# Filling the key and query stack of two attention layers in two blocks of twelve transfers

## The chip, the core and the metric

The kernel runs on one core of a Trainium2 chip. The core has five engines that run their own instruction streams and meet at semaphores: TensorE (matrix products and transposes), VectorE, ScalarE, GpSimd, and SyncE (SP), which here issues every transfer. Sixteen DMA engines move the data. The metric is the device time of one execution in microseconds; the kernel before took 3661.12 us, the median of three runs (3658.45 to 3663.63).

## The reference

Four graph layers run one after the other on 32 graphs of 256 nodes with 384 features, in float32; after each comes a residual and a layer norm. Layers 1, 2 and 4 are attention with twelve heads of 32 features under a bias or mask from the adjacency matrix; layer 3 is another kind of layer and is not touched here.

```python
x = _layernorm(x + _L0_gnn_ref(x, adj, ...), axis=-1)   # layer 1: masked attention, biases on q, k, v
x = _layernorm(x + _L1_gnn_ref(x, adj, ...), axis=-1)   # layer 2
x = _layernorm(x + _L2_gnn_ref(x, adj, ...), axis=-1)   # layer 3: two steps of another kind
x = _layernorm(x + _L3_gnn_ref(x, adj, adj, ...), axis=-1)  # layer 4

# layer 2 (layer 4 has the bias doubled)
q = (x @ Wq.T).reshape(B, N, NUM_HEADS, HEAD)
k = (x @ Wk.T).reshape(B, N, NUM_HEADS, HEAD)
v = (x @ Wv.T + bv).reshape(B, N, NUM_HEADS, HEAD)
a = jnp.einsum('bnhd,bmhd->bhnm', q, k) * SCALE + encoding_bias[:, None, :, :]
a = jax.nn.softmax(a, axis=-1)
o = jnp.einsum('bhnm,bmhd->bnhd', a, v).reshape(B, N, HIDDEN)
return o @ Wo.T + bo
```

## The kernel before

Layer numbers in the code run from 0 to 3, so layers 2 and 4 of this text are `L.n` 1 and 3, the two with `L.proj` true; layer 1 is `L.n` 0. Each graph passes through an attention layer in "halves". A half is twelve steps `s`, one for each head of the current graph, and beside them it does other work for the graphs around it: the keys, queries and values of the next graph, the transposes of x of the graph after next, and the end of the graph before. Two halves, for even and odd graphs, form the body of a hardware loop (`halves`).

**Products in three parts.** To reach float32 accuracy every operand is split into a high part and a low part, and a product is the sum high x high + high x low + low x high. For projections `parts3` does it as three times three matmuls into one bank (L750). For the scores of a head the three products are stacked instead: a head has 32 features, so three of them fit on 96 of the 128 rows, and one matmul does them all (L815). `kq_stack` holds this: three row blocks `r`, four head columns `j`, key or query.

**How the stack is filled.** Keys and queries come out of the projections in three chunks each, `kq_parts`, with part 0 the high keys, 1 the low keys, 2 the high queries, 3 the low queries. The order of the projections in a half is key chunks 0, 1, 2 (steps 1 to 3), query chunks 0, 1, 2 (steps 4 to 6), values and transposes after these (`USES_AT`). ScalarE writes the high part of a chunk (L1043, in layer 1 L1040), then VectorE the low part (L1201) and raises `proj_free`. SP waits for `proj_free` and then moves partitions 32j to 32j+31 of a part into row block `r` of the stack, for each j (L561). Each of these transfers adds 16 to the semaphore `stacked[j]`. The table `STACKS` says after how many chunks which transfers go. In layer 1 there are two entries, keys after three chunks and queries after six, twelve transfers each. In layers 2 and 4 there is one entry, after six chunks: twelve transfers that carry keys and queries together.

**Who waits for the stack.** TensorE waits for `stacked[j]` before the first head of column j, and the first of these, head 0 of the next graph, stands in the last step of a half (`head_ahead`). It waits for the full count, keys and queries. ScalarE waits for all four `stacked[j]` of a graph before it writes key chunk 0 of the next one, since the transfers read what it is about to overwrite.

**SP's order.** In one half SP does, in this order and without leaving it: wait for `kept`, `edge_ready` and `x_full` and issue the load of x and of the adjacency for the graph after next (L494, L498; only if there is such a graph); fill the stack of the next graph; wait for `y_ready` and store the output of the graph before last (L509). `kept` is raised by GpSimd when it has copied x, with the output bias added, to `res` (L646), which frees x for the load. GpSimd does this at its step 4. In layers 2 and 4 GpSimd also folds every head's shifted scores (L687 and L692), which VectorE has written (L1248), and the copy stands behind the folds of the steps before it.

Of the kernel before, what the change touches and what calls it, by code (L numbers as in the profile page):

```python
# [22 lines left out]
KC = D // P  # L23
# [50 lines left out]
TURNS = len(TURNED_CHUNKS)  # L74
KQ, KEY, QUERY = slice(0, 2), 0, 1
STACKS = {False: ((KC, ((0, KEY, 0), (1, KEY, 0), (2, KEY, 1))), (2 * KC, ((0, QUERY, 2), (1, QUERY, 3), (2, QUERY, 2)))),
          True: ((2 * KC, ((0, KQ, slice(0, 3, 2)), (1, KQ, slice(0, 4, 3)), (2, KQ, slice(1, 3)))),)}

# [1426 lines left out]
```

## Time and profile before

| | |
|---|---|
| time, median of three runs | 3661.12 us |
| the profiled execution, its own time | 3664.51 us |
| its span | 3662.8 us |
| mean granted clock of TensorE | 0.983 |
| busy: TensorE, VectorE, ScalarE, GpSimd | 96%, 80%, 66%, 53% |
| DMA engines, share of their time on transfers | 40.4% |
| layer 1 | from 0 to about 790 us |
| layer 2 | from about 790 to 1690 us |
| layer 3 | from about 1690 to 2790 us |
| layer 4 | from about 2790 us to the end |

In the rows below, times are microseconds from the start of the span. A row of the order of time gives start, duration, engine, source line, operation, output and input, and how many instructions were merged into the row. What stands in brackets at the end is how long the engine stood idle before it, and what it was released by. SPq is SP's queue, where the duration is that of issuing a transfer, not of moving the data. PEclk is the clock that TensorE was granted as a share of its full speed. The ends of the layers in the table are read from the order of time on SP.

### The profile page before, as it was taken

The page shows a single profiled execution, that of the slowest core. Times are in us where ns is not written, and L with a number is a line of the kernel's source. Part 1 is how long each engine was busy: PE and PEld are TensorE (multiplying, and loading weights), DVE is VectorE, ACT ScalarE, POOL GpSimd, SP SyncE. Part 2 cuts the span into 40 slices and gives each one's busy share as a digit, 9 for nine tenths or more (in the row PEclk, how much of TensorE's full clock was granted, in tenths as well). Part 3 has the DMA queues.
Part 4 walks back from the last instruction along what each step waited for, and adds up shares of the span by engine and source line. Part 5 has one row for each costly group of instructions (what it writes and reads, how often), then busy time and mean ns, then how long its engine had stood idle before and what let it go on. Part 6 is the DMA issues. An engine that isn't in the chain of part 4 may idle for free. (4 is left out here: it accounts for less than half of the span.)

```text
span 3662.8 us, 100581 instructions
## 1 busy us (share of the span) xinstructions
PE 3507.7 (96%) x26752; PEld 3126.7 (85%) x26752; DVE 2945.5 (80%) x10104; ACT 2404.0 (66%) x7672; POOL 1941.7 (53%) x2700
## 2 busy tenths in 40 slices
PE   7999999969999999996999999999996999999998
PEld 6888888858888888885988888989886888989996
DVE  5888888867887878785888888888895788888887
ACT  6888888858888888882322222323224888888886
POOL 2222222226776767672545444545453676767775
PEclk9999999989999999997999999999998999999999
DMA  5555555545455555542011001101103464646563
GB/s 154 145 149 149 149 149 150 147 119 139 116 141 121 137 125 130 132 110 93 26 35 33 30 31 35 33 25 35 35 23 83 113 143 118 144 120 143 121 142 81
DMA packets 204177, 376.00 MB, mean 103 GB/s; under 512 B 31664, under 2 KB 138416, under 8 KB 203952
## 3 DMA queue, kind: packets, MB, share of 16 engines
q1 hardware_dynamic: 203952, 373.81, 40.4%
q14 instruction: 183, 1.50, 0.1%
q8 instruction: 42, 0.69, 0.1%
HBM read 96.87 MB, written 50.33 MB: 40 GB/s over the span
## 5 line engine op out<-in xcount | busy, mean ns | idle before, releaser
L1056 ACT ACTIVATE L_probs<-L_shifted,L_negmax 128x256 f32<-128x256 f32 x2304 | 1150.7, 506 | 90.5 <-DVE L_negmax L1248 82.6
L1248 DVE CUSTOM_DVE_ANT_0 L_shifted<-scores,L_edge 128x256 f32<-128x256 f32 x2304 | 877.0, 420 | 383.6 <-PE scores L815 265.5
L687 POOL TENSOR_TENSOR L_fold<-L_shifted 128x256 f32<-128x256 f32 x768 | 606.8, 790 | 410.3 <-DVE L_negmax L1248 340.5
L838 PE MATMUL probsT<-ident,L_probs 128*128 128x128 f32 x4608 | 698.0, 274 | 9.0 <-ACT L_pT L1069 4.6
L718 POOL TENSOR_TENSOR L_hp<-L_hp,L_rows 128x384 f32<-128x384 f32 x384 | 408.9, 1072 | 440.5 <-ACT L_hp L1107 438.9
L1069 ACT ACTIVATE L_pT<-probsT 128x512 f32<-128x512 f32 x960 | 563.4, 587 | 23.8 <-PE probsT L838 23.7
L838 PEld LDWEIGHTS probsT<-ident,L_probs 128*128 128x128 f32 x4608 | 534.6, 141 | 19.5 <-ACT L_probs L1056 8.2
L815 PE MATMUL scores<-L_kq_stack 96*128 96x256 f32 x2304 | 504.8, 301 | 15.8 <-DMA L_kq_stack<-L_kq_parts 10.7
L750 PE MATMUL proj<-L_w_hi,L_xT_odd 128*128 128x384 f32 x1728 | 489.4, 348 | 0.7 <-ACT L_hp L1107 0.6
L1107 ACT ACTIVATE L_hp<-proj 128x384 f32<-128x384 f32 x384 | 189.0, 493 | 456.6 <-PE proj L750 456.4
L750 PE MATMUL proj<-L_w_hi,L_xT 128*128 128x384 f32 x1728 | 487.1, 347 | 0.6 <-DVE L_v L1220 0.4
L1056 ACT ACTIVATION_READ_ACCUMULATOR L_probs<-L_shifted,L_negmax 128x1 f32 x2304 | 452.4, 196 | 0.0
L815 PEld LDWEIGHTS scores<-L_kq_stack 96*128 96x128 f32 x2304 | 361.7, 191 | 64.5 <-DVE L_negmax L1248 49.2
L692 POOL TENSOR_TENSOR L_folded<-L_fold 128x128 f32<-128x128 f32 x768 | 358.4, 467 | 108.7 <-DVE L_absmax L1261 3.0
L750 PE MATMUL proj<-L_xT_odd,L_w_hi 128*128 128x256 f32 x1728 | 345.0, 296 | 8.1 <-DVE L_kq_parts L1201 6.3
L750 PE MATMUL proj<-L_xT,L_w_hi 128*128 128x256 f32 x1728 | 347.7, 297 | 5.1 <-DVE L_xT L1201 3.1
L750 PEld LDWEIGHTS proj<-L_w_hi,L_xT_odd 128*128 128x128 f32 x1728 | 315.4, 188 | 27.1 <-issue 18.9
L750 PEld LDWEIGHTS proj<-L_w_hi,L_xT 128*128 128x128 f32 x1728 | 315.0, 188 | 24.0 <-issue 18.5
L871 PE MATMUL att<-L_pT,L_v 128*32 128x256 f32 x4608 | 310.1, 387 | 1.0 <-ACT L_pT L1069 0.8
L750 PEld LDWEIGHTS proj<-L_xT_odd,L_w_hi 128*128 128x128 f32 x1728 | 267.5, 190 | 31.4 <-issue 18.5
L750 PEld LDWEIGHTS proj<-L_xT,L_w_hi 128*128 128x128 f32 x1728 | 270.9, 193 | 26.8 <-issue 21.1
L750 PE MATMUL proj<-L_w_lo,L_xT_odd 128*128 128x384 f32 x864 | 289.7, 335 | 0.0
(117 smaller groups left out, 7197.7 us busy)
## 6 DMA issues: line engine op xcount, KB each, us to landing
L_kq_stack<-L_kq_parts SPq DMA_DIRECT2D x768, 192.0 KB, 4.0
L_kq_stack<-L_kq_parts SPq DMA_DIRECT2D x768, 96.0 KB, 2.2
x_after<-y SPq DMA_DIRECT2D x96, 384.0 KB, 2.7
x_tiles<-x_after SPq DMA_DIRECT2D x96, 384.0 KB, 3.2
adj_tiles<-adj SPq DMA_DIRECT2D x128, 256.0 KB, 3.4
x_tiles<-x SPq DMA_DIRECT2D x32, 384.0 KB, 3.1
out<-y SPq DMA_DIRECT2D x32, 384.0 KB, 4.3
stage<-L_gnn_Wk SPq DMA_DIRECT2D x3, 576.0 KB, 7.9
```

The lines of the kernel that those rows point to most:

```text
L687: g_.tensor_tensor(L.fold[:], L.shifted[:, h % NSH, :, 0:N // 2], L.shifted[:, h % NSH, :, N // 2:N], ALU.add).then_inc(fold_half.h, 1)
L692: g_.tensor_tensor(L.folded[:, h % FOLDS, :, :], L.fold[:, :, 0:FOLDED], L.fold[:, :, FOLDED:2 * FOLDED], ALU.add).then_inc(fold_done.h, 1)
L718: g_.tensor_tensor(hp, hp, L.rows[:, this[0], m, :], ALU.add).then_inc(hp_ready.h, 1)
L750: mm = t_.matmul(ps, lhsT(a, c), rhs(b, c), start=n == 0, stop=n == len(terms) - 1)
L815: mm = t_.matmul(sc_ps[h % 2][:, N * q:N * q + N], L.kq_stack[:, b, j, 1, c, P * q:P * q + P], L.kq_stack[:, b, j, 0, c, :], start=True, s ...
L838: mm = t_.transpose(pt_ps[h % 2][:, N * kt + P * q:N * kt + P * q + P], L.probs[:, h % NPB, q, P * kt:P * kt + P], ident[:])
L871: mm = t_.matmul(ps[HD * k:HD * k + HD, 0:N], L.v[:, QT * nb + kt, HD * hh:HD * hh + HD], L.pT[:, (H * nb + hh) % NPT, kt, :], start=kt == ...
L1056: ins = a_.activation(L.probs[:, s % NPB, q, :], L.shifted[:, s % NSH, q, :], ACT.Exp, scale=-1.0, bias=L.row_of(L.negmax, b, s, q), accum ...
L1069: a_.activation(L.pT[:, (H * (n % GP) + h) % NPT, :, :].rearrange("p k n -> p (k n)"), pt_ps[h % 2][:], ACT.Copy).then_inc(pt_act.h, 1)
L1107: a_.activation(L.hp[:, m, QT * (u % 2) + q, :], proj_ps[k % 2][:, 0:D], ACT.Copy).then_inc(proj_act.h, 1)
L1248: ins = v_.tensor_tensor_reduce(L.shifted[:, h % NSH, q, :], sc_ps[h % 2][:, N * q:N * q + N], L.edge[:, QT * (n % GP) + q, :], 1.0, FMAX, ...
```

## The change

The single entry for layers 2 and 4 is replaced by the two entries that layer 1 has. Everything else in the file is the same; the count that a full stack adds to `stacked[j]` follows from the length of the table (L420, L811) and becomes 96 in place of 48.

```diff
@@ -74,7 +74,7 @@
 KQ, KEY, QUERY = slice(0, 2), 0, 1
 STACKS = {False: ((KC, ((0, KEY, 0), (1, KEY, 0), (2, KEY, 1))), (2 * KC, ((0, QUERY, 2), (1, QUERY, 3), (2, QUERY, 2)))),
-          True: ((2 * KC, ((0, KQ, slice(0, 3, 2)), (1, KQ, slice(0, 4, 3)), (2, KQ, slice(1, 3)))),)}
+          True: ((KC, ((0, KEY, 0), (1, KEY, 0), (2, KEY, 1))), (2 * KC, ((0, QUERY, 2), (1, QUERY, 3), (2, QUERY, 2))))}
```

An entry is the number of chunks that must be done (KC is 3) and three moves: row block, key or query, part. One half of layer 2 on SP, in the loop, before the change, from the adjacency load to the store (the rows without a tile are register work and waits):

```order
L498 DMA adj_tiles<-adj 128x2x256
L118 ISA
L561 DMA L_kq_stack<-L_kq_parts 32x2x768 [waits proj_free]
L561 DMA L_kq_stack<-L_kq_parts 32x2x768
L561 DMA L_kq_stack<-L_kq_parts 32x1536
L561 DMA L_kq_stack<-L_kq_parts 32x2x768 x2
L561 DMA L_kq_stack<-L_kq_parts 32x1536
L561 DMA L_kq_stack<-L_kq_parts 32x2x768 x2
L561 DMA L_kq_stack<-L_kq_parts 32x1536
L561 DMA L_kq_stack<-L_kq_parts 32x2x768 x2
L561 DMA L_kq_stack<-L_kq_parts 32x1536
L509 ISA [waits y_ready]
```

Three transfers are one head column here, each with keys and queries, and all twelve stand behind one wait. The same half on SP after the change, from the load of x to the store:

```order
L494 ISA [waits x_full]
L494 DMA x_tiles<-x_after 128x2x384
L498 ISA
L498 DMA adj_tiles<-adj 128x2x256
L118 ISA
L561 DMA L_kq_stack<-L_kq_parts 32x768 [waits proj_free]
L561 DMA L_kq_stack<-L_kq_parts 32x768 x11
L118 REGISTER_ALU
L561 DMA L_kq_stack<-L_kq_parts 32x768 [waits proj_free]
L561 DMA L_kq_stack<-L_kq_parts 32x768 x11
L509 ISA [waits y_ready]
L509 DMA x_after<-y 128x2x384
```

There are now 24 transfers of half the size in two blocks of twelve, each with its own wait: the first block is the keys of all four head columns, the second the queries of all four. The queries of the first head column have moved from the first three transfers to the thirteenth to fifteenth. The load still stands ahead of both blocks, and TensorE, VectorE, ScalarE and GpSimd have the same rows as before.

## Rows read from the trace of the kernel before

**Rows 1.** Busy time of each engine in one stretch of layer 4.
```profile
core 0: us, PE busy (x) PEld busy (x) DVE busy (x) ACT busy (x) POOL busy (x), PEclk, DMA share, GB/s
2830.00:3618.00 788.00, 785.34 (x6703) 706.35 (x6702) 636.35 (x2356) 672.99 (x2183) 559.11 (x877) 1.00 0.55 130
```

**Rows 2.** Who waited for the stack's transfers: engine, line, us in all, times.
```profile
  ACT L_kq_parts L1043: 139.7, 47
...
  PE scores L815: 10.7, 9
```

**Rows 3.** SP's own waits: who waited for whom, us, times, longest.
```profile
SPq L119 <- POOL res L646: 878.9, 89, 13.6
```

**Rows 4.** Order of time on SP in layer 4, one half and the next load.
```profile
3215.99 0.39 SPq L494 DMA_DIRECT2D x_tiles<-x_after  x1
...
3218.32 10.13 SPq L561 DMA_DIRECT2D L_kq_stack<-L_kq_parts  x12
...
3242.27 0.40 SPq L494 DMA_DIRECT2D x_tiles<-x_after  x1
```

**Rows 5.** First scores on TensorE: of layer 2, and of that half.
```profile
808.37 0.74 PE L815 MATMUL scores<-L_kq_stack 96*128 96x256 f32 x4 [1.30 <-DMA L_kq_stack<-L_kq_parts]
...
3223.43 0.49 PE L815 MATMUL scores<-L_kq_stack 96*128 96x256 f32 x2
```

**Rows 6.** GpSimd ahead of the second load: fold and copy of the residual.
```profile
3238.47 0.74 POOL L687 TENSOR_TENSOR L_fold<-L_shifted 128x256 f32<-128x256 f32 x1 [2.10 <-DVE L_negmax L1248]
...
3239.78 2.00 POOL L646 TENSOR_TENSOR res<-x_tiles,L_o_bias 128x384 f32<-128x384 f32 x2
```

**Rows 7.** Third key and query chunks on VectorE, then ScalarE's wait for the stack.
```profile
799.76 0.42 DVE L1201 TENSOR_TENSOR L_kq_parts<-proj,L_kq_parts 128x256 fp32r<-128x256 f32 x1 [1.43 <-ACT L_kq_parts L1043]
...
803.10 0.42 DVE L1201 TENSOR_TENSOR L_kq_parts<-proj,L_kq_parts 128x256 fp32r<-128x256 f32 x1 [0.65 <-ACT L_kq_parts L1043]
...
3212.05 0.42 DVE L1201 TENSOR_TENSOR L_kq_parts<-proj,L_kq_parts 128x256 fp32r<-128x256 f32 x1
...
3217.81 0.42 DVE L1201 TENSOR_TENSOR L_kq_parts<-proj,L_kq_parts 128x256 fp32r<-128x256 f32 x1
...
3232.18 0.39 ACT L1043 ACTIVATE L_kq_parts<-proj 128x256 fp32r<-128x256 f32 x1 [3.04 <-DMA L_kq_stack<-L_kq_parts]
```

**Rows 8.** Order of time on SP in layer 1: runs of 24, and one load.
```profile
26.74 16.14 SPq L561 DMA_DIRECT2D L_kq_stack<-L_kq_parts  x24
...
120.60 15.99 SPq L561 DMA_DIRECT2D L_kq_stack<-L_kq_parts  x24
...
417.36 0.39 SPq L494 DMA_DIRECT2D x_tiles<-x  x1
...
418.49 15.21 SPq L561 DMA_DIRECT2D L_kq_stack<-L_kq_parts  x24
```

**Rows 9.** The page's DMA issues: count, KB each, us from issue to landing.
```profile
L_kq_stack<-L_kq_parts SPq DMA_DIRECT2D x768, 192.0 KB, 4.0
L_kq_stack<-L_kq_parts SPq DMA_DIRECT2D x768, 96.0 KB, 2.2
```

**Rows 10.** TensorE: first scores in layer 1, then two waits in layers 2, 4.
```profile
37.83 1.17 PE L815 MATMUL scores<-L_kq_stack 96*128 96x256 f32 x4 [4.22 <-DMA L_kq_stack<-L_kq_parts]
...
132.58 0.50 PE L815 MATMUL scores<-L_kq_stack 96*128 96x256 f32 x2 [0.72 <-DMA L_kq_stack<-L_kq_parts]
...
429.88 0.49 PE L815 MATMUL scores<-L_kq_stack 96*128 96x256 f32 x2
...
817.71 0.50 PE L750 MATMUL proj<-L_xT_odd,L_w_hi 128*128 128x256 f32 x2 [3.18 <-DVE L_kq_parts L1201]
...
2818.25 0.50 PE L750 MATMUL proj<-L_xT_odd,L_w_hi 128*128 128x256 f32 x2 [3.08 <-DVE L_kq_parts L1201]
```

**Rows 11.** Busy time and granted clock behind those waits.
```profile
38.00:44.00 6.00, 5.46 (x25) 5.16 (x26) 3.35 (x17) 2.11 (x8) 0.00 (x0) 0.50 0.56 134
...
818.00:825.00 7.00, 7.00 (x64) 6.83 (x67) 5.08 (x21) 7.00 (x27) 5.37 (x8) 1.00 0.00 0
...
2820.00:2823.00 3.00, 3.00 (x16) 3.00 (x15) 1.37 (x6) 3.00 (x11) 2.23 (x4) 0.50 0.04 8
```

## The prediction

> **What bounds the kernel now.** I read the busy times of the stretch of layer 4 first, then the waits for the stack and SP's own waits, and last the order of time on SP, TensorE and the engines between them.
>
> TensorE is busy 785.34 of 788 us inside layer 4, at a granted clock of 1.00, with VectorE and ScalarE at 81 and 85% [rows 1]. So any wait of TensorE there is time added one for one, and a wait of another engine is free unless it reaches TensorE. ScalarE waits 139.7 us in 47 cases for the stack's transfers before it may overwrite the keys and queries (L1043); TensorE waits for the same transfers for only 10.7 us in the whole kernel [rows 2]. The first is what a quicker stack could remove, the second is what matters.
>
> One half of layer 4 in order of time, called H below: SP starts the load of the graph after next at 3215.99, starts the twelve stack transfers at 3218.32 and is 10.13 us at them; TensorE's first scores from that stack begin at 3223.43, with no wait before them; SP's next load starts at 3242.27 [rows 4, 5]. From load to load is 26.28 us: 7.44 from the load to the first scores, 18.84 from there to the next load. The other halves of layers 2 and 4 repeat this pattern.
>
> What holds the load is not a transfer: SP waits 878.9 us in all, 89 times, for GpSimd's copy of the residual (L646) [rows 3]. In H's next half that copy runs from 3239.78 to 3241.78, behind GpSimd's fold of a head at 3238.47, which had waited 2.10 us for VectorE [rows 6]. So the chain is TensorE's scores, VectorE's shift, GpSimd's fold and copy, SP's load.
>
> **The change part by part.** The bytes stay. Twelve transfers of 192 KB become 24 of 96 KB, and SP may issue the key half once the third key chunk is split (VectorE's L1201 at 3212.05 for this stack) instead of after the third query chunk (3217.81) [rows 7]. On the other engines no instruction moves.
>
> *The early start.* SP reaches the stack only behind the load, and the load starts at 3215.99, 3.5 us past the third key chunk's end at 3212.47 [rows 4, 7]. So the keys can't go there. They go when the load is issued: in layer 1, where SP has this very order, the run begins 1.13 us after the load began (417.36 to 418.49) [rows 8]. In H that is 3217.12, only 1.2 us before the 3218.32 of now. Of the 5.8 us between the two chunks 1.2 are won.
>
> *The issue.* Layer 1's runs of 24 take 15.21 and 15.99 us, 0.63 and 0.67 each, against 10.13 for the twelve, 0.84 each [rows 4, 8]: half the bytes save a quarter of the issue. Since 12 keys take 7.6 us, the queries are split before SP gets to them, so the second wait costs nothing and the 24 go without a gap. The landing of one falls from 4.0 to 2.2 us [rows 9].
>
> *What is first needed.* The scores of head 0 want the semaphore of the first of four head columns, with its three key and its three query transfers. Now these are transfers 1 to 3 of 12. After the change they are 1 to 3 and 13 to 15 of 24: all twelve key transfers stand ahead of the three queries that TensorE wants. From issue and landing that is 14 x 0.63 + 2.2 = 11.0 us after the run's start. Layer 1 shows it measured: there the scores begin 11.39 us after the run's start without a wait (418.49 to 429.88), and in two cases where TensorE did wait for the transfers 11.09 and 11.98 us (26.74 to 37.83, 120.60 to 132.58) [rows 8, 10]. I take 11.6, ends 11.1 and 12.0. Now, in H, the scores begin 5.11 us after the run's start.
>
> *Term 1, the wait of TensorE.* From load to first scores becomes 1.13 + 11.6 = 12.73 us in place of 7.44: TensorE stands 5.3 us (4.8 to 5.7). Queued behind it is all of its work for head 0 and on, and through the scores VectorE, ScalarE and GpSimd. Does the next half win it back? The 18.84 us from first scores to the next load are TensorE at full load, then VectorE's shift, fold and copy [rows 1, 6]. Nothing there gets shorter because TensorE stood before it, so the next load is late by the same 5.3 us, and the half grows from 26.28 to 31.6 us. This comes once for every half that issues a load, graphs 1 to 30: 30 in each of two layers, 60 x 5.3 = 318 us (288 to 342). Graph 31 has no load ahead of its stack, so its keys do go early: nothing lost.
>
> *Term 2, the first graph of a layer.* No load stands ahead. The run starts when the third key chunk is split, at 800.18, 3.34 us before the third query chunk (799.76 and 803.10) [rows 7]; 11.6 us later is 811.8, in place of the first scores at 808.37 [rows 5]. 3.4 us, twice: 7.
>
> *Term 3, the clock.* A wait of 5.3 us is long enough for TensorE's clock to matter. In layer 1 the wait of 4.22 us before 37.83 is followed by a granted clock of 0.50, that is 1.2 GHz, from 38 to 44. Of two waits of 3.1 to 3.2 us, the one before 2818.25 (3.08) is followed by a stretch at 0.50, the one before 817.71 (3.18) is not: 1.00, 2.4 GHz, from 818 to 825 [rows 10, 11]. TensorE's busy time in the rows at 0.50 is 5.46 and 3.00 us, and half of it is the price: 2.7, 1.5 and for the third 0, mean 1.4. The wait to come is longer than all three and nearest to the 4.22, so I take 2.1, between mean and nearest (0 to 3.0): 62 x 2.1 = 130 us (0 to 186). It falls into the stretch in which TensorE is the bound, so nothing hides it.
> The Trainium skill (TensorE: Matmul & The Clock Gate, Part 1) speaks against so large a term: for modelling, it puts the ramp penalty under 1% of a typical kernel's span. By that the term is at most 37 us and the time 4023, which is taken up in rival A. The row from 38 to 44 agrees with the same part of the page that the array runs at half its clock after it stood.
>
> *ScalarE's waits.* The last of 24 lands 23 x 0.63 + 2.2 = 16.7 us after the run's start, 5.1 after the delayed first scores. ScalarE comes to that wait at 3229.14 in H (its 3232.18 less 3.04), 5.7 us after the scores [rows 5, 7]. So the waits of about 3 us should all but vanish. That is worth nothing, since TensorE did not wait for them. The store behind the run goes 3 to 4 us later and nobody waits for it.
>
> **Sum.** The profiled execution took 3664.5 us (span 3662.8), 3.4 over the median of 3661.1. 3664.5 + 318 + 7 + 130 = 4119.5, on the median's basis 4116; I say 4115.
>
> **Rivals.**
> A. The wait without the clock: TensorE keeps 1.00 in most halves, as after the 3.18 us wait. 3661 + 325 = 3986 (3956 to 4010). For it: one of three. Against it: both others, all shorter than what comes. By the page's 1% the time would be 4023.
> B. The load comes sooner after the first scores. The fold waited 2.10 us for VectorE; if VectorE, having stood as well, is 1.6 us less behind, the wait of TensorE is 3.7 us and with the clock's 1.8 for so short a wait 60 x 3.7 + 7 + 62 x 1.8 = 341 gives 4002. Against it: VectorE gets its work from TensorE in that stretch, whatever came before.
> C. Not slower. The copy of the residual is done before the third key chunk is split, so the keys go 5.8 us before the run's start of now and the queries follow as soon as they are split. The third query then lands 3 x 0.63 + 2.2 = 4.1 us after 3218.3, ahead of the scores at 3223.43, and TensorE loses its waits of 10.7 us and as much again behind ScalarE's: 3640. It decides at 3212.5: the load must start before that. It starts 3.5 us after, so this has little.
> D. The split only uses SP's slack (same time). Against it: from the run's start to the scores there are 5.1 us, and the need is 11.
>
> **Numbers.** Forecast 0.60; A 0.20; B 0.12; C 0.03; D 0.03; the rest, 0.02, is slower by more. The range takes in A, B and the forecast with most of the clock's bounds: 3940 to 4215; its own range is 4050 to 4200. A change of this kernel within 0.2% can't be told from none. Slower 0.94, within 0.03, faster 0.03.
>
> **What would show it.** On SP in layers 2 and 4: runs of 24 of 15 to 16 us that start 1.1 us after the load. On TensorE: waits of the scores (L815) for the stack of 4.8 to 5.7 us, about 60, some 320 us in sum. Halves of 31 to 34 us from load to load. A granted clock clearly under 1.00 in both layers, at 0.50 right behind those waits. ScalarE's waits at L1043 near zero. It is wrong if runs start well before the load, if the first scores come less than 10 us after the run's start, or if the load follows the first scores by less than 18 us; term 3 is wrong if the clock stays at 1.00.

## The result

The changed kernel takes 4071.36 us (median of 4 runs, 4070.41 to 4072.66) against 3662.38 us before: a ratio of 1.1118 with a 95% interval of 1.1101 to 1.1136. It is 409 us slower. The forecast was 4115 us, with a range of 3940 to 4215.

The page of the changed kernel: busy time and share of the span, then the granted clock of TensorE in 40 slices, then the only kind of stack transfer that is left.

```profile
span 4070.9 us, 101469 instructions
...
PE 3643.9 (90%) x26752; PEld 3211.4 (79%) x26752; DVE 2940.4 (72%) x10104; ACT 2434.1 (60%) x7672; POOL 1945.6 (48%) x2700
...
PEclk9999999899999999997999999999988999999999
...
L_kq_stack<-L_kq_parts SPq DMA_DIRECT2D x2304, 96.0 KB, 2.2
```

The count of TensorE's instructions is the one of before, yet its busy time has grown, and its share of the span has fallen from 96% to 90%. The first says that the same work ran slower, the second that it waited. The stretch of layer 4 that answers to [rows 1] shows both at once, with the columns of that group:

```profile
3080.00:4020.00 940.00, 810.17 (x6342) 708.37 (x6343) 601.15 (x2228) 648.19 (x2056) 529.66 (x829) 0.91 0.39 103
```

TensorE is busy 810.17 of 940 us where it was busy 785.34 of 788, at 0.91 of its full clock in place of 1.00. Who waited for the stack's transfers, as in [rows 2]:

```profile
  PE scores L815: 294.7, 69
...
  ACT L_kq_parts L1043: 3.4, 2
```

The two engines have changed places: TensorE waited 10.7 us and now waits 294.7, ScalarE waited 139.7 us at L1043 and now 3.4. One half of layer 4 in order of time on SP, which answers to [rows 4], with TensorE's first scores from that run, as in [rows 5]:

```profile
3222.76 0.38 SPq L494 DMA_DIRECT2D x_tiles<-x_after  x1
...
3223.89 15.18 SPq L561 DMA_DIRECT2D L_kq_stack<-L_kq_parts  x24
...
3255.79 0.38 SPq L494 DMA_DIRECT2D x_tiles<-x_after  x1
...
3235.01 0.79 PE L815 MATMUL scores<-L_kq_stack 96*128 96x256 f32 x2 [4.65 <-DMA L_kq_stack<-L_kq_parts]
```

The keys and queries go as one run of 24 without a gap, 1.13 us behind the start of the load. TensorE's scores begin 11.12 us after the run's start, after a wait of 4.65 us. From load to load are 33.03 us in place of 26.28. And the clock in and behind that wait:

```profile
3231.00:3233.00 2.00, 0.00 (x0) 0.00 (x0) 0.00 (x0) 1.12 (x5) 1.48 (x3) 1.00 0.65 152
3235.00:3240.00 5.00, 5.00 (x29) 3.40 (x30) 2.35 (x10) 1.96 (x6) 1.20 (x2) 0.50 0.65 156
3242.00:3263.00 21.00, 21.00 (x181) 19.32 (x179) 17.22 (x63) 16.86 (x54) 13.81 (x21) 1.00 0.26 69
```

TensorE stands, is granted 0.50 (1.2 GHz) for the first five microseconds of its work, and has 1.00 (2.4 GHz) again for the rest of the half. The trace shows a stretch at 0.50 beside the first scores in all 60 halves that issue a load, after waits of 3.6 to 6.1 us; TensorE is busy for 4.8 us of it on average.

So the 409 us divide thus, with means over all these halves. From the load to the first scores are 12.35 us in place of 7.44: 4.9 us, 60 times, 295 us. From the first scores to the next load are 20.63 us in place of 18.78: 1.85 us, 60 times, 111 us. The first graph of layer 2 waits 5.38 us in place of 1.30, that of layer 4 4.21 in place of 1.34: together 7. The sum is 413.

### The profile page after: what moved, and what is told of

It is laid out like the page before. It is cut to its first block and busy times, and to the rows that moved or that the text cites. A ratio compares the mean times of both kernels' runs of the same rounds, so it can differ in the third digit from the quotient of the medians.

```text
span 4070.9 us, 101469 instructions
## 1 busy us (share of the span) xinstructions
PE 3643.9 (90%) x26752; PEld 3211.4 (79%) x26752; DVE 2940.4 (72%) x10104; ACT 2434.1 (60%) x7672; POOL 1945.6 (48%) x2700
## 5 line engine op out<-in xcount | busy, mean ns | idle before, releaser
L815 PE MATMUL scores<-L_kq_stack 96*128 96x256 f32 x2304 | 534.7, 315 | 298.2 <-DMA L_kq_stack<-L_kq_parts 294.7
L838 PE MATMUL probsT<-ident,L_probs 128*128 128x128 f32 x4608 | 743.3, 286 | 8.5 <-ACT L_pT L1069 4.2
L815 PEld LDWEIGHTS scores<-L_kq_stack 96*128 96x128 f32 x2304 | 383.5, 202 | 380.8 <-issue 324.3
L838 PEld LDWEIGHTS probsT<-ident,L_probs 128*128 128x128 f32 x4608 | 568.9, 148 | 18.7 <-issue 8.4
L871 PE MATMUL att<-L_pT,L_v 128*32 128x256 f32 x4608 | 359.9, 437 | 1.0 <-ACT L_pT L1069 0.8
L750 PE MATMUL proj<-L_w_lo,L_xT 128*128 128x384 f32 x864 | 289.6, 335 | 0.0
```

Source lines behind the costliest of these rows:

```text
L750: mm = t_.matmul(ps, lhsT(a, c), rhs(b, c), start=n == 0, stop=n == len(terms) - 1)
L815: mm = t_.matmul(sc_ps[h % 2][:, N * q:N * q + N], L.kq_stack[:, b, j, 1, c, P * q:P * q + P], L.kq_stack[:, b, j, 0, c, :], start=True, s ...
L838: mm = t_.transpose(pt_ps[h % 2][:, N * kt + P * q:N * kt + P * q + P], L.probs[:, h % NPB, q, P * kt:P * kt + P], ident[:])
L871: mm = t_.matmul(ps[HD * k:HD * k + HD, 0:N], L.v[:, QT * nb + kt, HD * hh:HD * hh + HD], L.pT[:, (H * nb + hh) % NPT, kt, :], start=kt == ...
```

## The experiments

My theory: TensorE waits because column 0's queries have become transfers 13 to 15 of a run that cannot start before the load, and what the halves lose beyond the wait is the clock behind it. Its rivals: the mere number of transfers; an early start that is worth more, or nothing; something other than the clock between the first scores and the next load. All runs below are compared with the kernel before on the same chip (3661 to 3663 us).

### 24 transfers, column by column

```diff
-          True: ((KC, (keys)), (2 * KC, (queries)))
+          True: ((2 * KC, (*keys, *queries)),)
```

(`keys` and `queries` stand for the three moves of each entry; the count that a full stack adds stays 96.)

> 24 transfers of 96 KB as in the changed kernel, but behind one wait (third query chunk) and column by column: the three keys and three queries of head column 0 are transfers 1 to 6. My theory (the place of column 0's queries in the run sets TensorE's wait): column 0 has landed 5 x 0.63 + 2.2 = 5.4 us after the run's start, TensorE needs it at 5.1, so its waits at the first scores fall from 4.6 us to about 0.3. The last transfer lands 16.7 us after the run's start, so ScalarE waits about 6 us for it and TensorE's third key projection about 1.4 us behind that: 60 x 1.7 = 102 us, 3763 us, granted clock near 0.98. Rival (the number of transfers does it, whatever their order): as the changed kernel or worse, 4071 us and more.

Measured: 3856.38 us (ratio 1.0533, 1.0516 to 1.0551), 215 us below the changed kernel. This run also gives up the early start of the keys; the next one, which gives it up too and differs from this one in the order alone, takes 299 us more. TensorE's waits at the scores are all but gone (13.5 us in the whole kernel), and the rival that the order does not matter falls. But 195 us stay where 102 were expected. ScalarE's waits for the stack (us in all, times), TensorE's for the key and query chunks (us in all, times, longest), and then one half: ScalarE, TensorE, and the busy times of the half in the columns of [rows 1]:

```profile
  ACT L_kq_parts L1043: 336.1, 62
...
PE proj L750 <- DVE L_kq_parts L1201: 108.4, 120, 5.6
```

```profile
3207.90 0.38 ACT L1043 ACTIVATE L_kq_parts<-proj 128x256 fp32r<-128x256 f32 x1 [5.72 <-DMA L_kq_stack<-L_kq_parts]
...
3208.80 0.50 PE L750 MATMUL proj<-L_xT_odd,L_w_hi 128*128 128x256 f32 x2 [1.20 <-DVE L_kq_parts L1201]
...
3211.05 0.50 PE L750 MATMUL proj<-L_xT_odd,L_w_hi 128*128 128x256 f32 x2 [0.24 <-DVE L_kq_parts L1201]
...
3213.57 0.87 PE L896 MATMUL att<-ident,L_rz_wide 128*128 128x128 f32 x6 [0.49 <-DVE L_rz_wide L1306]
...
3188.93:3217.98 29.05, 27.02 (x225) 23.47 (x223) 21.23 (x79) 22.36 (x74) 18.44 (x30) 1.00 0.45 117
```

ScalarE now waits 5.72 us for the last of the 24 before it may overwrite the keys. Waits of 3 us there cost TensorE next to nothing before the change; this one does, not only at the third key projection, as I had written, but at two more places behind it, because VectorE gets its work late as well. Halves of this run are 29.0 us from load to load (3188.93 to 3217.98), 2.8 more than the half in [rows 4]. The three rows show 1.9 us of that as waits. Another 0.7 is recorded as longer busy time of TensorE, 27.02 us where the half in [rows 4] has 26.28, at a granted clock of 1.00 and with the same work; these runs do not show why. So the number of transfers has a price of its own, through the reuse of the keys' buffer. In the changed kernel it does not show, since TensorE's own wait comes first and is the longer one.

### Keys and queries both behind the third query chunk

```diff
-          True: ((KC, (keys)), (2 * KC, (queries)))
+          True: ((2 * KC, (keys)), (2 * KC, (queries)))
```

> As the changed kernel, but the key block too waits for the third query chunk, so the early start is given up and the order kept. My theory: the early start wins only 1.2 us a half, since the load holds the keys; without it the time is 4071 + 60 x 1.2 = 4143 us (4130 to 4160), with waits of TensorE at the first scores of 5.8 us in place of 4.6. Rival (the early start wins the whole distance between the two chunks, 5.8 us): 4071 + 350 = 4420 us. Rival (the early start is worth nothing): 4071.

Measured: 4155.02 us (ratio 1.1349, 1.1331 to 1.1368), 84 us above the changed kernel. TensorE's wait in one half with a load, then its wait for the last graph of layer 2 in this run and in the changed kernel:

```profile
3215.22 0.79 PE L815 MATMUL scores<-L_kq_stack 96*128 96x256 f32 x2 [5.75 <-DMA L_kq_stack<-L_kq_parts]
...
1856.20 0.79 PE L815 MATMUL scores<-L_kq_stack 96*128 96x256 f32 x2 [6.03 <-DMA L_kq_stack<-L_kq_parts]
...
1820.42 0.50 PE L815 MATMUL scores<-L_kq_stack 96*128 96x256 f32 x2 [0.35 <-DMA L_kq_stack<-L_kq_parts]
```

Where a load stands ahead, the early block is worth 1.1 us of the 5.8 between the two chunks (5.75 less 4.65; the waits of the 60 halves differ by 66 us in all). For the last graph of a layer no load stands ahead, and there it is worth 5.7 us (6.03 less 0.35; 5.6 in layer 4), nearly the whole distance. That is the step of the prediction on the early start, shown by itself: it is the load that takes the gain away. These two graphs and the two first ones make up the other 17 us of the 84.

### The wait filled with work

```diff
+                    if h == 0 and L.proj and fill:
+                        pe.wait_ge(sc_read.h, sc_read.at(g, h + 1 - 2))
+                        for _ in range(FILL):
+                            t_.matmul(sc_ps[h % 2][:, 0:N], L.w_hi[:, 0, 0, 0:P], L.w_hi[:, 0, 0, 0:N], start=True, stop=True)
                     if c == 0:
                         pe.wait_ge(stacked[j].h, ...)
```

> The changed kernel with 36 extra matmuls of 128x256 on TensorE (some 4.2 us) just ahead of its wait for the stack, in each half that has a load, into the bank of the coming scores; their result is overwritten by the scores. They fill a wait of 4.6 us with work. My theory (about 2 us a half is the price of the clock at 1.2 GHz behind the wait): the granted clock goes back to about 0.98, the time falls by 60 x 2.0 = 120 us to about 3951 us (3940 to 3975), though TensorE has 2160 instructions more. Rival (the time from the first scores to the next load is longer for another reason): no change, 4071 us, or more by what the extra work overruns.

Measured: 3940.37 us (ratio 1.0761, 1.0743 to 1.0779). With 2160 matmuls more the kernel is 131 us faster than the changed one. The same stretch of layer 4 and one half's scores:

```profile
3000.00:3900.00 900.00, 889.61 (x7528) 809.18 (x7527) 614.59 (x2287) 662.81 (x2109) 542.83 (x849) 1.00 0.42 110
```

```profile
3186.91 0.51 PE L820 MATMUL scores<-L_kq_stack 96*128 96x256 f32 x2 [0.30 <-DMA L_kq_stack<-L_kq_parts]
```

The granted clock is 1.00 and the halves are 30.7 to 31.0 us (from load to load at 3174.56, 3205.52 and 3236.19). So the 131 us are the clock, and what is left over the kernel before, 279 us, is the lateness of the first scores less something that is won back. From the load to the first scores are 12.30 us on average, against 7.44 before: 292 us over 60 halves, and 6 to 7 for the first graphs, which are not filled. But from the first scores to the next load are 18.42 us, where the kernel before has 18.78: 0.36 us a half, some 21 us in all, are won back, and why is not shown. The changed kernel's 20.63 us has to be held against this 18.42: 2.2 us a half, 60 times, is 133 us for the clock, which agrees with the 131, and not the 111 of the first division.

### Half the filling

The same with `FILL = 18`.

> The changed kernel with 18 extra matmuls (some 2.1 us of work) ahead of TensorE's wait instead of 36, so that it stands about 2.5 us in place of 4.6. My theory (the clock falls behind long waits only; those of 3.1 to 3.2 us in the kernel before were followed by a lower clock twice in three): the clock falls in few halves, the time is near that of the filled one, 3950 us (3940 to 3990). Rival (any wait of this kind brings the clock down, or the lost time was never the clock's): 4071 us.

Measured: 3968.91 us (ratio 1.0817, 1.0798 to 1.0836; its runs spread wider than the others, 3954.63 to 3977.45). Most of the clock's price is gone, but not all: 29 us are left over the full filling. In the trace, which is of the slowest of the four runs, 23 of the 60 halves have a stretch at 0.50 beside the first scores. Two halves in a row on TensorE, and the clock behind each:

```profile
3213.65 0.80 PE L820 MATMUL scores<-L_kq_stack 96*128 96x256 f32 x2 [2.37 <-DMA L_kq_stack<-L_kq_parts]
...
3246.03 0.51 PE L820 MATMUL scores<-L_kq_stack 96*128 96x256 f32 x2 [2.36 <-DMA L_kq_stack<-L_kq_parts]
```

```profile
3214.00:3217.00 3.00, 3.00 (x22) 1.50 (x21) 1.91 (x7) 0.60 (x1) 0.99 (x2) 0.50 0.65 157
3247.00:3252.00 5.00, 5.00 (x44) 4.42 (x45) 3.53 (x17) 4.03 (x12) 2.59 (x5) 1.00 0.70 183
```

Two waits of equal length, one followed by half the clock and one not. That fits [rows 10, 11], where 3.08 us was followed by it and 3.18 was not; those two rows are one in two, and not the two in three that I had written. What decides between them these runs do not show.

### The load between keys and queries

```diff
-    load(i, b + GP)      # then the keys, then the queries
+    keys, then load(i, b + GP), then queries
```

> As the changed kernel, but SP issues the keys, then the load of x and adjacency, then the queries. My theory (SP's order holds the keys): the keys go at the third key chunk, 15.0 us after the first scores, and take 7.6 us; the load follows 4.2 us later than now, its data come after 3.2 us, and now TensorE waits for x at its transposes (L764) instead, 3.7 us a half, while the queries have landed in time for the scores. 60 x 3.7 = 222: 3883 us without the clock's price, up to 4000 with it. TensorE's waits for the stack near zero. Rival (the load's place is no matter, only the number of transfers): 4071 us with the waits at the scores as before.

Measured: 4017.22 us (ratio 1.0967, 1.0949 to 1.0985). The waits at the scores are all but gone (19.0 us in all), and a new one has taken their place:

```profile
PE proj L774 <- DMA x_tiles<-x_after: 254.2, 61, 7.6
```

```profile
3199.27 0.66 PE L774 MATMUL proj<-ident,x_tiles 128*128 128x128 f32 x4 [3.98 <-DMA x_tiles<-x_after]
```

(L774 is L764 of the other kernels, the transposes of x.) TensorE waits 3.98 us for x where I had worked out 3.7, and the clock falls behind it: the profiled run's mean granted clock is 0.948. The time is 17 us above the top of what I had written, with the mechanism as written. All twelve keys can't go ahead of the load without x being late: both have a reader close behind.

### Six keys first, the columns in pairs

```diff
-    load; keys 0-3; queries 0-3
+    keys 0, 1; load; queries 0, 1; keys 2, 3; queries 2, 3
```

> 24 transfers in another order in layers 2 and 4: keys of head columns 0 and 1 behind the third key chunk (6), then the load, then queries of columns 0 and 1 behind the third query chunk (6), then keys and queries of columns 2 and 3 (12). My theory: six keys take 3.8 us from 3212.5 and are out when the load may go (3216.0, at most 0.3 us late, x needed 3.7 us later and landing in 3.2); column 0's queries land 3.5 us after the third query chunk, before TensorE's first scores at 5.1; the last of all lands at 3218.3 + 17 x 0.63 + 2.2 = 3231.2, 1 us sooner than before the change, so ScalarE waits about 2 us in place of 3. TensorE waits nowhere: the time is that of the kernel before, 3655 us (3640 to 3675), granted clock 0.98. Rival (24 transfers cost more than 12 whatever their order, as the run by column still lost 195 us): 3720 to 3860.

Measured: 3665.64 us, ratio 1.0007, 0.9998 to 1.0016: the time of the kernel before, with 24 transfers. One half on SP, who waited for the stack in this run, and TensorE's wait for x:

```profile
3215.98 3.68 SPq L559 DMA_DIRECT2D L_kq_stack<-L_kq_parts  x6
3220.23 0.38 SPq L494 DMA_DIRECT2D x_tiles<-x_after  x1
...
3221.76 11.31 SPq L559 DMA_DIRECT2D L_kq_stack<-L_kq_parts  x18
```

```profile
  ACT L_kq_parts L1055: 35.3, 12
...
  PE scores L827: 9.7, 7
```

```profile
PE proj L776 <- DMA x_tiles<-x_after: 20.3, 41, 7.3
```

The keys of columns 0 and 1 do go early here, and ScalarE's waits fall from 139.7 to 35.3 us, which is what splitting the transfers can bring. It brings no time, since TensorE hardly waited behind them (7.5 us for key and query chunks in the kernel before, 10.0 here); and the load goes a little late, which gives TensorE 20 us of small waits for x. The rival that 24 transfers must cost falls too: together with the run by column it says that they cost when the last of them, or the third query of column 0, comes too late. I found no version that beats the kernel before.

### Layer 4 alone

The table gets an entry for each layer, and only layer 4's is changed.

> The change in layer 4 alone; layer 2 keeps the twelve transfers of 192 KB. My theory (30 halves in each layer, each longer by the same wait and clock): half of 409 us, 3661 + 205 = 3866 us (3855 to 3880). Rival (one layer carries more, for instance layer 2, where the loop's start of each pair already holds VectorE back): off by 30 us or more.

Measured: 3871.98 us (ratio 1.0565, 1.0549 to 1.0581), 209 us above the kernel before, and TensorE's waits at the scores (us in all, times, longest) are half of the changed kernel's:

```profile
PE scores L816 <- DMA L_kq_stack<-L_kq_parts: 151.0, 36, 5.8
```

By subtraction 200 us are left for layer 2, so the loss is near even over the two layers.

## Why the prediction was right

- *What bounds the kernel.* Right, and it carried everything: in [rows 1] TensorE had no time to spare, so its wait is in the time one for one, and ScalarE's 136 us less waiting gave nothing.
- *The early start.* Right. The run starts 1.13 us behind the load, as in [rows 8], and is worth 1.1 us a half by the run with late keys; 1.2 were said.
- *The issue.* Right: 15.18 us for 24, with no gap between keys and queries. But the 0.84 us of a large transfer, which the prediction took for the price of its issue, is not that: see the last section.
- *What is first needed, and term 1.* The mechanism is right, shown by the run by column, in which these waits vanish. Its size was a little too large: I took 11.6 us from the run's start to the first scores, between what layer 1 showed, and it is 11.12 in the half shown. So the first scores are 4.9 us later on average and not 5.3, 295 us and not 318. The estimate from issue and landing alone, 11.0, was the better one; the layer 1 case of 11.98 us [rows 8, 10] comes from a run of 15.99 us, slower than most that came.
- *Does the next half win it back?* Very little of it, where the prediction had it win back none: with the clock held up by the filling, the load follows the first scores 0.36 us sooner than before the change, 21 us in all. That is rival B in kind, with less than a quarter of its 1.6 us.
- *Term 2.* 7 us, as said.
- *Term 3, the clock.* Right in kind and in size: 131 us by the filling, 133 by the trace against the filled run, 130 said. That the size fits so well is partly luck: it was set between 1.4 and 2.7 us a wait from three waits, in a range of 0 to 186 us in all. The Trainium skill (TensorE: Matmul & The Clock Gate, Part 1) puts the ramp penalty under 1% of a typical kernel's span, which by estimate is 37 us here. The measurement decides otherwise: 131 us of 4071, 3.2%, because the penalty is paid again in every half. Rival A is excluded by the trace, where the clock fell in all 60 halves, and by the filled run.
- *ScalarE's waits.* Right: 3.4 us are left. What I did not see is how near they were to costing something: at 5.7 us they cost, in the run by column, about 3 us of TensorE's time a half.

The 44 us between forecast and result are 23 us of term 1 and, if the changed kernel wins back what the filled one does, 21 us of the next half.

## What to carry to other kernels

When a block of transfers is split in two, look at where in the new run the first-needed piece lies, not at when the first block may start: here a reader needed three transfers of each block, and putting twelve of one ahead of three of the other moved the landing of the last piece it needed from 4.7 to 11.0 us behind the run's start (the third transfer of the run at 3218.32 before, the fifteenth of the run at 3223.89 after). Before expecting an earlier start, find what stands ahead in the same queue: the keys were ready 3.5 us before a load that SP would not leave. And price a new wait of TensorE with the slower clock behind it, which here came to almost half of the wait's own price (131 us beside 279).

## What the runs showed of the hardware

- A transfer of 96 KB from 32 partitions takes 0.63 us from one issue to the next, one of 192 KB 0.84 us on average. The larger size does not cost SP more to issue as such: inside the run at 3218.32 the second transfer of 192 KB took SP 0.59 us, as the small ones do, and the last one 1.00. What differs is the load of the DMA engines, here in a stretch of the run of twelve before the change and of the run of 24 after it (the last two columns are their busy share and GB/s):

```profile
3219.00:3228.00 9.00, 9.00 (x76) 7.98 (x75) 7.70 (x29) 8.59 (x30) 7.33 (x12) 1.00 0.97 214
...
3226.00:3235.00 9.00, 4.36 (x33) 3.84 (x32) 4.81 (x17) 5.71 (x19) 5.57 (x9) 0.90 0.68 168
```

  With large transfers the DMA engines are nearly full, and a transfer lands 4.0 us after its issue; with small ones they are at 0.68, it lands after 2.2 us, and SP's issue sets the pace.
- All 60 waits of TensorE of 3.6 to 6.1 us went with a granted clock of 1.2 GHz, and filling them with 4.6 us of useless matmuls gave 131 us back. Of 60 waits that half the filling left, 1.5 to 3.9 us long and mostly 2.4, 23 did.
